# The attention part of a macaron block: GpSimd makes the rows of six batches, and ScalarE, VectorE and TensorE take their work in another order

## The chip, the cores and the metric

The kernel runs as one program on one core of a Trainium2 chip. Its time is device microseconds (us). Beside the time there is a profiled execution, whose trace gives start and duration of the instructions of each engine: PE is TensorE (PEld its weight loads), DVE is VectorE, ACT is ScalarE, POOL is GpSimd, SP is SyncE, which only issues DMAs.

## The reference

Eight batches of 2048 tokens with 256 features pass through a top-1 mixture of 32 experts, an attention-like mixer, and the experts again. Cut to what matters here, the mixer is:

```python
x1 = x + 0.5 * ffn(layernorm(x))
xn = layernorm(x1)
delta, Bs, Cs, residual = split(xn @ W_proj.T, 4)
delta = softplus(delta @ W_delta.T + b_delta)
dA = exp(delta * A1) * B1
dB = cumsum(delta * B1, axis=1)            # along the tokens of a batch
y = dA * sum(xn * Cs) + dB * sum(Cs) + residual * D
x2 = x1 + y
out = x2 + 0.5 * ffn(layernorm(x2))
```

`ffn` sends each token to the expert with the largest of 32 logits, at most 640 tokens to each. So the mixer stage must also choose, for each row of `x2`, an expert and a slot there, and write the row to its slot.

## The kernel before, in words

There are four stages: choices for the first experts (to about 240 us of the trace), the first experts (to about 735 us), the mixer with the choices for the second experts (`attention`, to about 1270 us), and the second experts. Only `attention` is touched.

`attention` walks over 64 pieces n of two tiles of 128 tokens, eight pieces to a batch. Each engine runs a loop over steps S; piece n is handled in step n + lag, with a lag for each kind of work, so the rows of an engine's queue are fixed when the program is built, and every engine takes its own in that order. Semaphores hold the engines together. Two pieces make a unit m (pieces 2m and 2m+1), since softplus, the running sum and the exponential work on 512 columns. The work on unit m, with the lines of the kernel before:

- ScalarE normalises x (L1252); TensorE turns it (L1495); ScalarE rounds it (`x_hi`, L1259) and VectorE takes the rest (`x_lo`, L1376).
- TensorE makes delta (L1506, 12 products a piece) for piece 2m in step 2m+1 and for piece 2m+1 in step 2m+2. There is one PSUM buffer for it, so the delta of the next unit waits until VectorE has read this one in L1383.
- ScalarE computes |z|, exp and log (`softplus`, L1268, L1271, L1273) in step 2m+2; VectorE sums them to softplus (L1383) in step 2m+3.
- ScalarE weights softplus for the running sum (`weight`, L1284) and makes the exponential (`d_a`, L1294) in step 2m+3. VectorE scans one half of the features (L1392) at the end of step 2m+3 and the other half in step 2m+4, and mixes (L1402).
- TensorE adds the transposed result and the residual product in PSUM (`residual`, L1516 and L1522) for piece n in step n+4; VectorE adds them to x (`x_new`, L1410) in step n+5 and takes statistics (L272).
- The new x is turned (L425), its logits computed (L434, L446), and the factors of its second layernorm made on GpSimd (`pool_rstd`, L295 to L305) from VectorE's moments (L282). In step n+9 ScalarE turns each tile of x in place into the row to be stored (`act_base`, L407), and the rows are stored by SP and scattered to their slots by indirect DMAs that GpSimd issues (L373, 16 to a batch).

In the same steps VectorE makes the choices of a batch in seven parts (`tail.post`, numbered 0 to 6, L474 to L528), whose steps stand in POST_AT, counted from the first step of the batch: 0 reads logits, 1 finds the best expert, 2 is a prefix sum, 3 the row's factors, 4 the softmax sum, 5 reads the counts that TensorE made (L455, L456), 6 gives the slots. Once a batch come sums of the whole batch (`a_sums` L1351 and `a_factors` from L1362). A wait in a queue holds everything behind it: ScalarE's `weight` stands at the head of an odd step, before `x_hi`.

Of the kernel before, what the change touches and what calls it, by code (L numbers as in the profile page):

```python
# [58 lines left out]
def apart(eng):  # L59

    eng.sem_inc(PASSED[eng.engine], 1)
# [27 lines left out]
def macaron(nc, x, w_proj0, w_delta_t, w_c, w_c_t, w_r_t, a_vec, b_vec, d_vec, b_delta,  # L89
            w_router, w_gate, w_up, w_down, c_f32, c_bf16, c_u32, out):  # L90
    with ExitStack() as ctx:
# [103 lines left out]
        class Tail:  # L195
# [202 lines left out]

            def act_base(self, act, n):
                t = n // NC  # L400
                act.wait_ge(self.turned.sem, self.turned.at(n + 1))
                act.wait_ge(self.scaled.sem, self.scaled.at(self.group_of[n] + 1))
                apart(act)
                for j in range(CH):
                    k = CH * n % TB + j
                    x_t = self.stream.tile(CH * n + j)
                    ins = act.activation(x_t, x_t, ACT.Identity, bias=self.s2[:, t % RR, k:k + 1],  # L407
                                         scale=self.s1[:, t % RR, k:k + 1])
                ins.then_inc(self.based.sem, 1)
# [663 lines left out]
        def attention():  # L1073
            with ExitStack() as st:
# [32 lines left out]
                          for lo, at in ((0, -9), (TB // 2, -6))]  # L1107
# [28 lines left out]
                POST_AT = [(15, 16, 17, 18, 18, 22, 23) if wide else (15, 16, 17, 18, 18, 21, 21) if t < BATCH - 2  # L1136
                           else (15, 16, 16, 17, 17, 19, 19) if t < BATCH - 1 and hi < TB else (15, 16, 16, 17, 17, 17, 17)
# [18 lines left out]
                def unit(S, lag):  # L1156

                    return [m for m in range(NU // 2) if 2 * m + lag == S]
# [4 lines left out]
                def summed(S):  # L1163
                    return [m for m in range(NU // 2) if 2 * m + (PLUS if m else 0) == S]
# [16 lines left out]
                def gpsimd(pool):  # L1181
# [28 lines left out]
                    for S in range(FIRST, LAST + NC):  # L1210
# [3 lines left out]
                        for g, (lo, hi, step) in enumerate(roots):  # L1214
                            if step == S:
                                a_rstd(g)
                        for u in reversed(range(NC)):
                            for c in parts(S, pairs_at(u)):
                                if 2 * u < CHOICES[c][2] - CHOICES[c][1]:
                                    tail.pool_scatter(pool, c, u, bound)  # L1220

                def scalar(act):
# [75 lines left out]
                    for S in range(FIRST, LAST):  # L1298
# [3 lines left out]
                        for m in unit(S, PLUS):  # L1302
                            weight(m)
# [4 lines left out]
                        for m in unit(S, PLUS):  # L1308
                            d_a(m)
# [9 lines left out]
                        for n in at(S, BASE_AT):  # L1319
                            tail.act_base(act, n)  # L1320
# [4 lines left out]
                def vector(dve):  # L1325
# [61 lines left out]
                    def scan(m, h):  # L1387
# [3 lines left out]
                        start = 0.0 if 2 * m % NC == 0 else CS[:, 1 - m % 2, h, QT - 1:QT]  # L1391
                        ins = dve.tensor_tensor_scan(CS[:, m % 2, h, :], ONE1[:].to_broadcast([P, QT]), CS[:, m % 2, h, :],  # L1392
                                                     start, ALU.mult, ALU.add)
                        if h == HC - 1:
                            ins.then_inc(scanned.sem, 1)
# [21 lines left out]
                    for S in range(FIRST, LAST):  # L1417
# [4 lines left out]
                        for m in unit(S, PLUS + 1):  # L1422
                            scan(m, 1)
                            mix(m)
# [6 lines left out]
                        for m in summed(S):  # L1431
                            softplus(m)
# [12 lines left out]
                        for m in unit(S, PLUS):  # L1445
                            scan(m, 0)
# [5 lines left out]
                def tensor(pe):  # L1452
# [81 lines left out]
                    for S in range(FIRST, LAST):  # L1534
# [5 lines left out]
                        for n in at(S, RES):  # L1540
                            if n % 2 == 1:
                                residual(n)
# [3 lines left out]
                        for n in at(S, RES):  # L1546
                            if n % 2 == 0:
                                residual(n)
# [102 lines left out]
```

## Time and profile before

| what | value |
|---|---|
| median of 3 runs | 1687.61 us (1678.46 to 1687.69) |
| the profiled execution | 1670.63 us, span 1668.8 us |
| mean granted TensorE clock in the span | 0.912 of full speed |
| mixer stage in the trace | about 735 to 1270 us |
| busy in the whole span | TensorE 78%, VectorE 73%, ScalarE 65%, GpSimd 41% |
| writing rows, L407, ScalarE | 256 instructions in both stages, mean 598 ns |

Busy shares are over the whole span with its four unlike stages; what bounds `attention` is read from its own stretch. An engine's wait is put down to the one whose semaphore came last. "issue" is time in which the engine waited for nothing that the profile shows.

### The profile page before, as it was taken

The page shows a single profiled execution, that of the slowest core. Times are in us where ns is not written, and L with a number is a line of the kernel's source. Part 1 is how long each engine was busy: PE and PEld are TensorE (multiplying, and loading weights), DVE is VectorE, ACT ScalarE, POOL GpSimd, SP SyncE. Part 2 cuts the span into 40 slices and gives each one's busy share as a digit, 9 for nine tenths or more (in the row PEclk, how much of TensorE's full clock was granted, in tenths as well). Part 3 has the DMA queues.
Part 4 walks back from the last instruction along what each step waited for, and adds up shares of the span by engine and source line. Part 5 has one row for each costly group of instructions (what it writes and reads, how often), then busy time and mean ns, then how long its engine had stood idle before and what let it go on. Part 6 is the DMA issues. An engine that isn't in the chain of part 4 may idle for free. (4 is left out here: it accounts for less than half of the span.)

```text
span 1668.8 us, 30307 instructions
## 1 busy us (share of the span) xinstructions
PE 1306.7 (78%) x9956; PEld 1218.3 (73%) x9959; DVE 1210.6 (73%) x3146; ACT 1087.7 (65%) x2191; POOL 689.3 (41%) x778
## 2 busy tenths in 40 slices
PE   5434307898888888869988888987634999999997
PEld 4322207888888888858877887886523999999997
DVE  8866615777777787726788888888754777777775
ACT  6645405666665665547988887887533777777774
POOL 0566661333333333322114556554543444344443
PEclk9767558999999999989999999999866999999999
DMA  9868236566555555272101123211114344444541
GB/s 329 313 247 325 82 142 231 180 194 211 175 191 175 177 194 166 71 239 88 39 28 55 49 79 94 91 41 43 59 48 154 113 136 132 149 141 128 157 123 36
DMA packets 149771, 234.68 MB, mean 141 GB/s; under 512 B 24334, under 2 KB 124390, under 8 KB 147568
## 3 DMA queue, kind: packets, MB, share of 16 engines
q1 hardware_dynamic: 121968, 188.24, 34.8%
q0 software_dynamic: 27648, 44.50, 7.8%
q8 instruction: 82, 1.34, 0.3%
q14 instruction: 73, 0.60, 0.1%
HBM read 128.51 MB, written 136.48 MB: 159 GB/s over the span
## 5 line engine op out<-in xcount | busy, mean ns | idle before, releaser
L1034 PE MATMUL ps<-xs,ws 128*128 128x320 f32 x3072 | 470.7, 312 | 2.2 <-issue 2.2
L1034 PEld LDWEIGHTS ps<-xs,ws 128*128 128x128 f32 x3072 | 457.6, 190 | 6.7 <-issue 6.5
L1034 PE MATMUL ps<-ws,hs 128*128 128x256 f32 x1920 | 275.6, 295 | 55.2 <-DVE hs L955 53.3
L859 POOL DMA_INDIRECT slots_and_rows<-x x160 | 162.9, 1018 | 315.1 <-DVE x L976 276.2
L1034 PEld LDWEIGHTS ps<-ws,hs 128*128 128x128 f32 x1920 | 247.2, 195 | 62.1 <-DVE hs L955 59.5
L859 POOL DMA_INDIRECT out<-x x160 | 157.9, 987 | 235.3 <-DVE x L966 149.0
L987 DVE TENSOR_TENSOR hf<-ps,sg 128x320 f32<-128x320 f32 x256 | 124.7, 487 | 121.2 <-ACT sg L919 94.4
L880 ACT CAST xs<-ps 128x512 fp32r<-128x512 f32 (+1 forms) x192 | 98.5, 514 | 158.6 <-PE ps L1027 137.9
L898 ACT ACTIVATE x<-x 128x256 f32<-128x256 f32 x320 | 164.9, 594 | 41.4 <-DMA x<-slots_and_rows 26.9
L373 POOL DMA_INDIRECT slots<-x,slot x128 | 141.7, 1107 | 85.2 <-issue 39.3
L373 POOL DMA_INDIRECT slots_and_rows<-x,slot x128 | 128.8, 1007 | 112.2 <-issue 76.5
L955 DVE TENSOR_TENSOR hs<-hf,hs 128x320 fp32r<-128x320 f32 x256 | 124.9, 488 | 57.9 <-ACT hs L887 50.8
L919 ACT ACTIVATE sg<-ps 128x320 f32<-128x320 f32 x256 | 110.8, 433 | 83.6 <-remote 38.5
L966 DVE SCALAR_TENSOR_TENSOR x<-ps,x 128x256 f32<-128x256 f32 x320 | 141.8, 477 | 9.8 <-PE ps L1034 8.2
L948 DVE TENSOR_TENSOR xs<-ps,xs 128x512 fp32r<-128x512 f32 (+1 forms) x192 | 114.1, 595 | 47.5 <-ACT xs L880 47.5
L407 ACT ACTIVATE x<-x,r 128x256 f32<-128x256 f32 x256 | 140.0, 598 | 0.0
L887 ACT CAST hs<-hf 128x320 fp32r<-128x320 f32 x256 | 117.9, 461 | 31.7 <-DVE hf L987 20.9
L941 DVE TENSOR_TENSOR ws<-wraw,ws 128x512 fp32r<-128x512 f32 x192 | 132.7, 693 | 3.0 <-ACT ws L873 0.7
L425 PE MATMUL ps<-cf,x 128*128 128x128 f32 x512 | 95.5, 319 | 42.7 <-ACT r L390 24.2
L873 ACT CAST ws<-wraw 128x512 fp32r<-128x512 f32 x192 | 117.0, 611 | 16.3 <-DVE slot L528 14.6
L390 ACT COPY r<-ps 128x512 f32<-128x512 f32 x128 | 74.1, 579 | 78.3 <-remote 70.2
L1392 DVE TENSOR_TENSOR_SCAN blank<-a,blank 128x512 f32<-128x512 f32 x64 | 80.9, 1265 | 58.1 <-ACT blank L1284 52.7
(134 smaller groups left out, 2248.5 us busy)
## 6 DMA issues: line engine op xcount, KB each, us to landing
slots<-blank SPq DMA_DIRECT2D x16, 1310.0 KB
slots_and_rows<-blank SPq DMA_DIRECT2D x32, 655.0 KB, 4.1
x<-slots_and_rows SPq DMA_DIRECT2D x31, 655.0 KB
x<-slots SPq DMA_DIRECT2D x31, 655.0 KB
x<-slots_and_rows SPq DMA_DIRECT2D x32, 516.0 KB, 8.9
x<-in_x SPq DMA_DIRECT2D x32, 512.0 KB, 9.0
wraw<-in_w_gate SPq DMA_DIRECT2D x64, 256.0 KB
wraw<-in_w_up SPq DMA_DIRECT2D x64, 256.0 KB
```

The lines of the kernel that those rows point to most:

```text
L373: nc.gpsimd.indirect_dma_start(out=self.places, out_offset=bass.IndirectOffsetOnAxis(ap=self.slot[:, i:i + 1], axis=0), in_=self.rows_of(i ...
L407: ins = act.activation(x_t, x_t, ACT.Identity, bias=self.s2[:, t % RR, k:k + 1], scale=self.s1[:, t % RR, k:k + 1])
L859: nc.gpsimd.indirect_dma_start(out=rows, out_offset=bass.IndirectOffsetOnAxis(ap=factor(e, k, F_ID).bitcast(U32), axis=0), in_=XG[:, e % G ...
L873: act.copy(WS[:, e % 2, 0, 2 * k:2 * k + 2], WRAW[:, 2 * k:2 * k + 2]).then_inc(whi.sem, 1)
L887: act.copy(HS[:, 0, f, SL * c:SL * c + SL], HF[:, m % 2, :]).then_inc(hhi.sem, 1)
L898: ins = act.activation(XN[:, e % 2, k, :], XG[:, e % GR, k, 0:H], ACT.Identity, bias=factor(e, k, F_B), scale=factor(e, k, F_A))
L941: dve.tensor_tensor(WS[:, e % 2, 1, w], WRAW[:, w], WS[:, e % 2, 0, w].bitcast(F32), ALU.subtract).then_inc(wlo.sem, 1)
L948: dve.tensor_tensor(XS[:, 1, :, s], o, XS[:, 0, :, s].bitcast(F32), ALU.subtract).then_inc(xlo.sem, 1)
L955: dve.tensor_tensor(HS[:, 1, f, s], HF[:, m % 2, :], HS[:, 0, f, s].bitcast(F32), ALU.subtract).then_inc(hlo.sem, 1)
L966: ins = dve.scalar_tensor_tensor(y, ps[:, 6 + (NQ * e + q) % 2, j * H:(j + 1) * H], factor(e, k, F_G), y, ALU.mult, ALU.add)
L987: dve.tensor_tensor(HF[:, m % 2, :], ps[:, 3 + 2 * (m % 2), 0:SL], SG[:, m % 2, :], ALU.mult).then_inc(hm.sem, 1)
L1034: ins = pe.matmul(dst, left(a, k), right(b, k), start=(n == 0), stop=(n == len(terms) - 1))
```

## The change

Six things change, all in `attention`:

1. `act_base` for the 48 pieces of batches 0 to 5 becomes `pool_base` on GpSimd, in the same step n+9, between GpSimd's other small work and the scatters. For the last 16 pieces ScalarE still does it, and then waits for the piece before to be done.
2. ScalarE's `weight` moves from the head of the odd step to behind `x_hi` and the copy of the turned x (L390).
3. VectorE's softplus sum moves up, from behind `x_new` and its statistics to right behind `x_lo`.
4. The first half of the scan moves from the end of the odd step to the even step that follows, where both halves are done behind `x_lo`, and then the mix.
5. TensorE's residual of an odd step moves from before the delta products to behind them, as in even steps.
6. The parts of the choices come in odd steps alone (15, 17, 17, 19, 19, 23, 23 in place of 15, 16, 17, 18, 18, 22, 23), but for the last ones.

```diff
+            def pool_base(self, pool, n):
+                t = n // NC
+                pool.wait_ge(self.turned.sem, self.turned.at(n + 1))
+                pool.wait_ge(self.scaled.sem, self.scaled.at(self.group_of[n] + 1))
+                apart(pool)
+                for j in range(CH):
+                    k = CH * n % TB + j
+                    x_t = self.stream.tile(CH * n + j)
+                    ins = nc.gpsimd.tensor_scalar(x_t, x_t, self.s1[:, t % RR, k:k + 1], self.s2[:, t % RR, k:k + 1],
+                                                  ALU.mult, ALU.add)
+                ins.then_inc(self.based.sem, 1)
+
             def act_base(self, act, n):
                 t = n // NC
+                if self.own:
+                    act.wait_ge(self.based.sem, self.based.at(n))
...
-                POST_AT = [(15, 16, 17, 18, 18, 22, 23) if wide else (15, 16, 17, 18, 18, 21, 21) if t < BATCH - 2
+                POST_AT = [(15, 17, 17, 19, 19, 23, 23) if wide else (15, 17, 17, 19, 19, 21, 21) if t < BATCH - 2
...
+                def weighed(S):
+                    return [m for m in range(NU // 2) if 2 * m + (PLUS if m else 2) == S]
+
+                def blended(S):
+                    return [m for m in range(NU // 2) if 2 * m + (PLUS + 1 if m else PLUS) == S]
...
+                        for n in at(S, BASE_AT):
+                            if n < NU - 2 * NC:
+                                tail.pool_base(pool, n)
                         for u in reversed(range(NC)):
...
-                        for m in unit(S, PLUS):
-                            weight(m)
                         for n in soon(S, TURN):
                             x_hi(n)
                         for n in at(S, BACK + 1):
                             tail.act_evac(act, n)
-                        for m in unit(S, PLUS):
+                        for m in weighed(S):
+                            weight(m)
                             d_a(m)
...
                         for n in at(S, BASE_AT):
-                            tail.act_base(act, n)
+                            if n >= NU - 2 * NC:
+                                tail.act_base(act, n)
...
-                        for m in unit(S, PLUS + 1):
-                            scan(m, 1)
+                        for m in summed(S):
+                            softplus(m)
+                        for m in blended(S):
+                            scan(m)
                             mix(m)
...
-                        for m in summed(S):
-                            softplus(m)
...
-                        for m in unit(S, PLUS):
-                            scan(m, 0)
...
-                        for n in at(S, RES):
-                            if n % 2 == 1:
-                                residual(n)
                         for n in soon(S, DELTA):
                             delta(n)
                         counts(S, True)
                         for n in at(S, RES):
-                            if n % 2 == 0:
-                                residual(n)
+                            residual(n)
```

VectorE, an odd step and the even one behind it, in the middle of a batch. Before (L1376 `x_lo`, L1410 `x_new`, L272 statistics, L1383 softplus sum, L1392 scan, L1402 mix, L282 moments):

```order
L1376 TENSOR_TENSOR a<-ps,a 128x512
L1410 TENSOR_TENSOR x<-x,ps 128x2x256
L272 BN_STATS r<-x 128x6 x2
L1383 SCALAR_TENSOR_TENSOR a<-ps,vec,a 128x512 x2
L1392 SCALAR_TENSOR_TENSOR blank<-a,blank 128x512
L1376 TENSOR_TENSOR a<-ps,a 128x512
L1392 SCALAR_TENSOR_TENSOR blank<-a,blank 128x512
L1402 SCALAR_TENSOR_TENSOR a<-a,blank 128x512 x2
L1410 TENSOR_TENSOR x<-x,ps 128x2x256
L272 BN_STATS r<-x 128x6 x2
L282 BN_AGGR r<-r 128x2 x4
```

Now (L1395 `x_lo`, L1402 softplus sum, L1429 `x_new`, L1412 scan, L1421 mix):

```order
L1395 TENSOR_TENSOR a<-ps,a 128x512
L1402 SCALAR_TENSOR_TENSOR a<-ps,vec,a 128x512 x2
L1429 TENSOR_TENSOR x<-x,ps 128x2x256
L272 BN_STATS r<-x 128x6 x2
L1395 TENSOR_TENSOR a<-ps,a 128x512
L1412 SCALAR_TENSOR_TENSOR blank<-a,blank 128x512 x2
L1421 SCALAR_TENSOR_TENSOR a<-a,blank 128x512 x2
L1429 TENSOR_TENSOR x<-x,ps 128x2x256
L272 BN_STATS r<-x 128x6 x2
L282 BN_AGGR r<-r 128x2 x4
```

The softplus sum has passed `x_new` and the statistics, and these with the next `x_lo` now stand between it and the scans.

TensorE, an odd step, before (L1495 turn, L1516 and L1522 residual, L1506 delta, L446 logits):

```order
L1495 MATMUL ps<-cf,a 128x128 x4
L1516 MATMUL ps<-cf,a 128x128 x4
L1522 MATMUL ps<-wa,a 128x256 x12
L1506 MATMUL ps<-a,wa 128x256 x12
L446 MATMUL ps<-cf,r 128x128
```

Now (L1512 turn, L1523 delta, L1533 and L1539 residual, L460 logits):

```order
L1512 MATMUL ps<-cf,a 128x128 x4
L1523 MATMUL ps<-a,wa 128x256 x12
L1533 MATMUL ps<-cf,a 128x128 x4
L1539 MATMUL ps<-wa,a 128x256 x12
L460 MATMUL ps<-cf,r 128x128
```

The residual has gone behind the delta products, which need VectorE's softplus sum of the same step.

GpSimd, an odd step in the middle of the stage, before and now (L295 to L305 factors, L373 scatters; L407 is now the new `pool_base`):

```order
L295 TENSOR_SCALAR r<-r 128x4
L296 TENSOR_SCALAR r<-r 128x4
L300 TENSOR_TENSOR r<-r,cf 128x4
L304 TENSOR_SCALAR r<-r 128x4
L305 TENSOR_TENSOR r<-r 128x4
L373 DMA slots<-x,slot 20480x262 x2
```

```order
L295 TENSOR_SCALAR r<-r 128x4
L296 TENSOR_SCALAR r<-r 128x4
L300 TENSOR_TENSOR r<-r,cf 128x4
L304 TENSOR_SCALAR r<-r 128x4
L305 TENSOR_TENSOR r<-r 128x4
L407 TENSOR_SCALAR x<-x,r 128x256 x2
L373 DMA slots<-x,slot 20480x262 x2
```

Two instructions of 256 columns stand in each step between the factors and the scatters.

## Rows read from the trace of the kernel before

**Rows 1.** Stretches: length, then busy us of PE, PEld, DVE, ACT, POOL, PE clock, DMA.
```profile
964.17:1023.07 58.90, 51.21 (x434) 46.30 (x433) 48.53 (x107) 49.94 (x85) 31.82 (x45) 1.00 0.27 81
846.22:1140.87 294.65, 256.32 (x2158) 231.65 (x2157) 242.59 (x526) 248.74 (x423) 145.82 (x202) 1.00 0.20 63
1140.87:1206.43 65.56, 45.05 (x351) 39.53 (x349) 53.51 (x134) 41.50 (x68) 30.69 (x35) 0.87 0.14 48
```

**Rows 2.** Timeline, VectorE, sums of softplus: start us, us, line, operation.
```profile
964.17 1.39 DVE L1383 SCALAR_TENSOR_TENSOR a<-ps,vec,a 128x512 f32<-128x512 f32 x2
...
980.08 1.40 DVE L1383 SCALAR_TENSOR_TENSOR a<-ps,vec,a 128x512 f32<-128x512 f32 x2
...
992.16 1.39 DVE L1383 SCALAR_TENSOR_TENSOR a<-ps,vec,a 128x512 f32<-128x512 f32 x2
...
1005.82 1.40 DVE L1383 SCALAR_TENSOR_TENSOR a<-ps,vec,a 128x512 f32<-128x512 f32 x2
...
1023.07 1.39 DVE L1383 SCALAR_TENSOR_TENSOR a<-ps,vec,a 128x512 f32<-128x512 f32 x2
```

**Rows 3.** Waits of VectorE in 964.17:1023.07: us in total, times, longest us.
```profile
DVE blank L1392 <- ACT blank L1284: 5.5, 3, 1.9
DVE blank L1392 <- issue: 1.8, 1, 1.8
```

**Rows 4.** Timeline, VectorE, choices in a batch.
```profile
1017.73 0.66 DVE L479 SCALAR_TENSOR_TENSOR r<-r,cf 128x512 f32<-128x512 f32 x1
...
1020.33 0.68 DVE L1376 TENSOR_TENSOR a<-ps,a 128x512 fp32r<-128x512 f32 x1
...
1035.29 0.65 DVE L508 TENSOR_REDUCE r<-r 128x16 f32<-128x512 f32 x1
...
1036.87 0.68 DVE L1376 TENSOR_TENSOR a<-ps,a 128x512 fp32r<-128x512 f32 x1
```

**Rows 5.** Timeline, all engines, two pairs from 921.18.
```profile
921.18 1.39 DVE L1383 SCALAR_TENSOR_TENSOR a<-ps,vec,a 128x512 f32<-128x512 f32 x2
...
929.65 0.62 PE L1516 MATMUL ps<-cf,a 128*128 128x128 f32 x4 [0.55 <-DVE x L1410]
...
931.74 0.69 DVE L1410 TENSOR_TENSOR x<-x,ps 128x512 f32<-128x512 f32 x1 [0.25 <-PE ps L1522]
...
933.24 1.39 DVE L1383 SCALAR_TENSOR_TENSOR a<-ps,vec,a 128x512 f32<-128x512 f32 x2
...
940.44 1.69 PE L1506 MATMUL ps<-a,wa 128*128 128x256 f32 x12
...
944.66 1.06 ACT L1273 ACTIVATE a<-a 128x1024 f32<-128x1024 f32 x1
```

**Rows 6.** The same timeline, TensorE inside the first pair.
```profile
922.72 1.67 PE L1506 MATMUL ps<-a,wa 128*128 128x256 f32 x12 [0.16 <-DVE a L1383]
...
925.30 0.63 PE L425 MATMUL ps<-cf,x 128*128 128x128 f32 x4 [0.80 <-ACT r L390]
...
927.43 1.67 PE L1506 MATMUL ps<-a,wa 128*128 128x256 f32 x12
...
931.63 0.64 PE L434 MATMUL ps<-r,wr 128*32 128x128 f32 x16
```

**Rows 7.** Waits of GpSimd in 964.17:1023.07.
```profile
POOL r L295 <- DVE r L282: 17.0, 3, 6.4
```

**Rows 8.** Single GpSimd lines: duration ns min/median/max, first and last start, forms.
```profile
L1207 POOL TENSOR_TENSOR a<-a x14: 203/205/1213, 737.9 to 1089.7; 128x8 f32<-128x8 f32 x14
...
L664 POOL MEMSET blank<- x1: 2281/2281/2281, 0.7 to 0.7; 128x2620 f32 x1
```

**Rows 9.** Timeline, VectorE and GpSimd at 891 us.
```profile
891.22 1.28 DVE L1392 TENSOR_TENSOR_SCAN blank<-a,blank 128x512 f32<-128x512 f32 x1 [1.81 <-ACT blank L1284]
...
891.28 1.21 POOL L1207 TENSOR_TENSOR a<-a 128x8 f32<-128x8 f32 x1 [0.18 <-POOL a L1203]
```

**Rows 10.** Waits of VectorE in 1140.87:1206.43, the largest.
```profile
DVE blank L1392 <- ACT blank L1284: 4.8, 3, 1.8
```

More of the change, by code:

```diff
@@ L1135, in attention @@
                 SPREAD = [t < BATCH - 3 for t, lo, hi in CHOICES]
-                POST_AT = [(15, 16, 17, 18, 18, 22, 23) if wide else (15, 16, 17, 18, 18, 21, 21) if t < BATCH - 2
-                           else (15, 16, 16, 17, 17, 19, 19) if t < BATCH - 1 and hi < TB else (15, 16, 16, 17, 17, 17, 17)
+                POST_AT = [(15, 17, 17, 19, 19, 23, 23) if wide else (15, 17, 17, 19, 19, 21, 21) if t < BATCH - 2
+                           else (15, 17, 17, 19, 19, 19, 19) if t < BATCH - 1 and hi < TB else (15, 16, 16, 17, 17, 17, 17)
                            for wide, (t, lo, hi) in zip(SPREAD, CHOICES)]
@@ L1154, in soon @@
                     return [n for n in range(NU) if n + lag - (3 if n < 2 else 0) == S]
-                def unit(S, lag):
-                    return [m for m in range(NU // 2) if 2 * m + lag == S]
+                def weighed(S):
+                    return [m for m in range(NU // 2) if 2 * m + (PLUS if m else 2) == S]
+                def blended(S):
+                    return [m for m in range(NU // 2) if 2 * m + (PLUS + 1 if m else PLUS) == S]
                 def rounded(S):
@@ L1163, in summed @@
                 def summed(S):
-                    return [m for m in range(NU // 2) if 2 * m + (PLUS if m else 0) == S]
+                    return [m for m in range(NU // 2) if 2 * m + (PLUS if m else 1) == S]
                 def sync(sp):
@@ L1385, in softplus, with scan @@
                         ins.then_inc(softplus_done.sem, 1)
-                    def scan(m, h):
+                    def scan(m):
                         dve.wait_ge(weighted.sem, weighted.at(m + 1))
@@ L1390, in scan @@
                         apart(dve)
[L1391 to L1395, printed above, removed]
+                        for h in range(HC):
+                            start = 0.0 if 2 * m % NC == 0 else CS[:, 1 - m % 2, h, QT - 1:QT]
+                            ins = dve.tensor_tensor_scan(CS[:, m % 2, h, :], ONE1[:].to_broadcast([P, QT]),
+                                                         CS[:, m % 2, h, :], start, ALU.mult, ALU.add)
+                        ins.then_inc(scanned.sem, 1)
                     def mix(m):
```

## The prediction, made before the changed kernel had run

> **What bounds the kernel now.** I read the stretches first, since the whole span mixes four stages. From 846 to 1141 us the mixer stage repeats itself: a batch of eight pieces takes 58.9 us, five times over, at a granted clock of 1.00 [rows 1]. In such a batch TensorE is busy 51.2 us, ScalarE 49.9, VectorE 48.5 and GpSimd 31.8. No engine is full, so what counts is the order in which they wait for each other.
>
> Next the timeline of VectorE. I take the start of the softplus sum L1383 as a mark, called P here, one in each odd step. The four pairs of steps of a batch take 15.91, 12.08, 13.66 and 17.25 us [rows 2]. The waits tell what is in each of them: VectorE stands 5.5 + 1.8 = 7.3 us in a batch before the first scan, until ScalarE has weighted what VectorE has just summed [rows 3]. That is 1.83 us in each pair. In the 12.08 us pair there are no choices; it also has 0.25 us before `x_new`, as the same pair has one batch earlier [rows 5]. So VectorE's own work in a pair is 12.08 - 1.83 - 0.25 = 10.0 us, and choices and batch sums add 15.91 - 11.83 = 4.08, 13.66 - 11.83 = 1.83 and 17.25 - 11.83 = 5.42 us. **VectorE's work plus its wait for the weighting bounds the stage**, 4 x 10.0 + 11.3 + 7.3 + 0.25 = 58.9.
>
> **The weighting wait goes** (edits 2, 3 and 4 together). Behind the sum now stand `x_new`, statistics and the next `x_lo`, some 2.1 us of VectorE's own work and more where choices stand there; ScalarE weights in that time. The 7.3 us are gone. If nothing else were late, a batch would take 58.9 - 7.3 - 0.25 = 51.35 us.
>
> **What is late next.** ScalarE's log, which the sum needs. Today the sum stands behind `x_new` and the statistics, and the log is there before it. Now it is asked for 1.50 us earlier in the step (931.74 to 933.24 [rows 5]). I follow two chains.
>
> First the one over TensorE's residual. Let X be the start of an even step's residual, which waits for `x_new`. From P to X it is 929.65 - 921.18 = 8.47 us today [rows 5]; 1.83 of waiting leaves it and 1.50 enters it, which gives 8.14 plus the choices between. From X, TensorE works through its queue to the end of the delta products of the next even step, at 940.44 + 1.69 = 942.13, and ScalarE's log ends at 944.66 + 1.06 = 945.72 [rows 5]: 16.07 us after X, and 0.14 for the hand-over makes 16.2. So P to X to the P after next is 8.14 + 16.2 = 24.3 us plus choices, where VectorE's own work is 20.0.
>
> Second, the one that moving the odd residual makes longer (edit 5). The delta products of an odd step wait for the sum: they start 1.54 us after P [rows 5, 6]. To the end of the even step's delta products, at 927.43 + 1.67 = 929.10, it is 6.38 us, of which 0.80 is a wait [rows 6]. The residual, 929.65 to 931.63, 1.98 us [rows 5, 6], now stands between. With 3.59 us for ScalarE's three operations (942.13 to 945.72) and 0.14 a pair takes at least 1.54 + 5.58 + 1.98 + 3.59 + 0.14 = 12.8 us. That is 0.75 more than a light pair has today.
>
> **Choices in odd steps** (edit 6). The same work comes in other pairs. The best expert's part takes 1020.33 - 1017.73 = 2.60 us and parts 3 and 4 take 1036.87 - 1035.29 = 1.58 [rows 4]. From step 7 to step 1 of the batch come parts 5, 6, 0 and the first sum: 1.83 + 5.42 - 2.60 = 4.65. From 1 to 3 come parts 1 and 2 and the factors: 2.60 + 4.08 - 1.58 = 5.10. From 3 to 5 comes 1.58, from 5 to 7 nothing. The longest way through a batch is then VectorE for the two heavy pairs and the first chain for the light ones: 14.65 + 15.10 + (8.14 + 1.58) + 16.2 = **55.7 us**. (Two light pairs by the second chain are 25.6 against 25.9, the same.) The gain is 3.2 us a batch, not 7.3: the light pairs give back what the heavy ones win.
>
> **Rows on GpSimd** (edit 1). ScalarE loses 96 operations; it is busy 49.9 of 58.9 us [rows 1] and waits itself, so this alone is worth nothing to the sum. GpSimd gets 16 in a batch. The trace has no such operation on it. From below: 8 columns take 205 ns, and the long fill 2281 ns for 2620 columns, 0.87 ns a column [rows 8], so 0.205 + 248 x 0.00087 = 0.42 us. From above: 1.21 us, the one time that a small operation met a scan [rows 8, 9]. I take 0.6, because ScalarE's rows for the same tile are 598 ns. GpSimd waits 17.0 us in a batch for VectorE's moments [rows 7], so 58.9 - 17.0 = 41.9 us are taken; with 9.6 it is 51.5, and still below 55.7. It would be full at 0.86 us for each. What covers the cost is that wait; without it the scatters and the second factors would come late.
>
> **Collisions on VectorE.** GpSimd's 1.21 us operation began 0.06 us after a scan and ended with it [rows 9]; elsewhere it took 0.205. The trace shows GpSimd delayed, and shows no VectorE instruction delayed; by these rows alone VectorE pays nothing and the sum would be 6 us lower. The Trainium skill (SBUF — State Buffer, section "Who interferes with whom") says that a VectorE instruction with two SBUF inputs contends with a GpSimd instruction that reads SBUF, and that whichever begins first keeps the other out for its whole length. The trace agrees on GpSimd's side (1.21 us for 0.205); by that rule VectorE pays too.
>
> Scans and mixes fill about 3.9 us of a pair of 13.9, or 28%, so if VectorE were held up by the whole of each row operation that falls there, it would lose 16 x 0.28 x 0.6 = 2.7 us a batch. The ends are 0 and 2.7; I take 1.0, since in the light pairs VectorE now waits anyway.
>
> **The rest.** Before 846 us there are seven pairs with nearly no choices: by 12.8 against 12.08 four or so of them lose 0.75 each, less a little waiting that is there today; I take +2, with 0 and +5 as ends. In the last four pairs, 65.6 us [rows 1], 4.8 us and more of weighting waits go [rows 10] and choices no longer stand in even steps; I take -5. The drain after 1206 us, the experts and the first stage keep their instructions: 0. DMAs keep their number; the stores wait for GpSimd's rows instead of ScalarE's, in the same step, with a ring of six batches as cover.
>
> **Sum:** 5 x (-3.2) + 6 x 1.0 + 2 - 5 = **-13 us**. Against the profiled execution that is 1670.6 - 13 = 1657.6 us. The three timed runs lie higher, with a median of 1687.6, and my forecast is made on them: 1687.6 - 13 = **1675 us**.
>
> **Rivals.**
> *VectorE alone bounds it.* If the log is there in time in light pairs (ScalarE is free of 16 operations of 598 ns a batch), a batch takes 51.35 us: 5 x -7.55 - 6.6 = -44 us, **1643 us**. For it: a free ScalarE can begin at once when delta is done. Against it: at the chain's end it already did so, and TensorE's 12.48 us from X to the end of delta (929.65 to 942.13) are nearly all work. Chance 0.17.
> *The collisions take it.* Each row operation that falls on scans or mix holds VectorE up for its whole length, a little over 2.7 us a batch of a gain of 3.2; 5 x -3.2 + 6 x 2.9 + 2 - 5 = -2 us, **1686 us**. Chance 0.13. For it: the 1.21 us operation [rows 9]. Against: in two pairs of four VectorE waits anyway. This is what the rule of the Trainium skill's page SBUF — State Buffer, cited above, would make of it.
> *GpSimd becomes the bound, and the kernel slower.* Its queue is in order: factors, rows, scatters. With 1.2 us for each row operation, collisions in it, it needs 41.9 + 19.2 = 61.1 us a batch, 2.2 more than today. Then ScalarE's normalisation (L1252), which takes factors that GpSimd made one step earlier, waits, and with it TensorE: 6 x 2.2 = +13 us, **1701 us**; with 1.4 us each it is 64.3 and +32, 1720 us. It decides from 0.86 us (the gain shrinks) and from 1.06 us (slower than today). For it: the one row of 1.21 us, and the scatters that stand in the same queue. Against: a GpSimd operation of 205 ns when nothing meets it [rows 8]. Chance 0.20.
> *The chains above hold*, 1662 to 1685 us, chance 0.50; of it 0.25 lies under -17 us.
>
> **How the numbers follow.** The predicted time is that of the likeliest case, 1675 us. The range takes in the 1.0 of collisions from both ends and most of the first and third rival: 1646 to 1700. One per cent is 17 us. Faster by more: 0.17 + 0.25 = 0.42. Slower by more asks for over 1.25 us a row operation or collisions on both engines: 0.13. Within 1%: 0.45.
>
> **What would show it.** In the profile after, the wait before the scan is gone, and a wait of the softplus sum for ScalarE's log stands at about 4 us a batch, all of it in the light pairs. Batches come every 55 to 57 us. GpSimd's row operations are near 0.6 us and it still waits for VectorE's moments some 4 us a batch. I am wrong if the log is never waited for, if GpSimd never waits, if GpSimd's row operation is above 0.9 us, or if VectorE's scans grow longer or start late with no semaphore to blame.

## The result and the profile after

| what | before | changed |
|---|---|---|
| median of 10 runs each, side by side | 1680.75 us | 1713.46 us (1703.47 to 1725.59) |
| ratio to before, 95% interval | 1 | **1.0191** (1.0158 to 1.0223) |
| profiled execution | 1670.63 us, span 1668.8 | 1707.78 us, span 1706.0 |
| mean granted TensorE clock | 0.912 | 0.900 |
| one batch of the mixer stage | 58.9 us | 65.7 us |

The kernel is 1.9% slower, 32.7 us in the medians, where -13 us was forecast. In the profiled executions the span grew by 37.2 us. The stretches of the changed kernel answer to [rows 1]; the columns are the same: length, busy us of PE, PEld, DVE, ACT, POOL, PE clock, DMA.

```profile
748.45:845.69 97.24, 88.00 (x716) 81.57 (x716) 68.88 (x142) 75.14 (x122) 29.25 (x63) 0.98 0.22 73
845.69:1174.08 328.39, 263.49 (x2155) 241.39 (x2155) 246.76 (x525) 213.19 (x344) 201.57 (x281) 0.95 0.18 57
1174.08:1241.12 67.04, 45.53 (x361) 40.76 (x361) 56.06 (x138) 41.33 (x68) 28.48 (x35) 0.90 0.13 45
```

The five repeating batches take 328.39 us where they took 294.65, +33.7. VectorE is busy only 4.2 us more in them, so they are lost to waiting. The last four pairs take 1.5 us more. The stretch from the first P to the five batches takes 1.8 us less (97.24 against 99.00 from 747.22 to 846.22). The other 3.7 us stand outside: 1.2 before the first P, which comes at 748.45 and not at 747.22, and 2.5 behind the last. So the answer lies inside one batch.

The timeline of VectorE, sums of softplus (the mark P), one batch from 910.71, answers to [rows 2]: start us, us, engine, line, operation, and in brackets the wait before it.

```profile
910.71 1.40 DVE L1402 SCALAR_TENSOR_TENSOR a<-ps,vec,a 128x512 f32<-128x512 f32 x2
...
925.98 1.40 DVE L1402 SCALAR_TENSOR_TENSOR a<-ps,vec,a 128x512 f32<-128x512 f32 x2
...
938.59 1.41 DVE L1402 SCALAR_TENSOR_TENSOR a<-ps,vec,a 128x512 f32<-128x512 f32 x2 [0.87 <-ACT a L1292]
...
951.74 1.41 DVE L1402 SCALAR_TENSOR_TENSOR a<-ps,vec,a 128x512 f32<-128x512 f32 x2 [1.28 <-ACT a L1292]
...
976.05 1.40 DVE L1402 SCALAR_TENSOR_TENSOR a<-ps,vec,a 128x512 f32<-128x512 f32 x2
```

Three pairs come nearly as forecast: 15.27 us (step 1 to 3, forecast 15.10), 12.61 and 13.15 (two light ones, together 25.76, forecast 25.9). The light ones wait 0.87 and 1.28 us for ScalarE's log (L1292), as foreseen. The pair from step 7 to step 1 of the next batch takes **24.31 us**, where 14.65 was forecast. The waits of VectorE in the five batches say what is in it; they answer to [rows 3]: us in total, times, longest us.

```profile
DVE r L488 <- PE ps L460: 32.7, 5, 7.1
DVE a L1370 <- PE ps L1488: 19.3, 6, 4.2
DVE a L1402 <- ACT a L1292: 13.0, 10, 1.8
DVE blank L1412 <- ACT blank L1303: 6.0, 5, 1.3
...
DVE blank L1412 <- issue: 0.9, 1, 0.9
```

The wait before the scan has shrunk from 7.3 to 1.4 us a batch: 6.0 us for the weighting (L1303) and 0.9 put down to "issue", in five. In its place stand two waits for TensorE, once a batch each: part 0 of the choices (L488) for logits that TensorE turns in L460, 6.5 us, and the copy of the batch sums (L1370) for TensorE's last product of them (L1488), 3.0 us. (The row of L1370 counts six waits: its longest, 4.2 us, ends at 845.21, just before the five batches. The other five are 15.1 us together.)

Now TensorE in the same stretch, its three largest waits:

```profile
PE ps L1533 <- DVE x L1429: 27.0, 17, 2.7
PE ps L448 <- DVE r L528: 24.4, 5, 5.1
PE ps L1512 <- DVE a L1395: 7.6, 9, 1.4
```

The second row is new: the raw logits L448 (L434 before) wait once a batch for VectorE's L528, the read of the counts, which is part 5 of the choices. The timeline of all engines inside the 24.31 us pair shows the circle:

```profile
949.00 1.67 PE L1539 MATMUL ps<-wa,a 128*128 128x256 f32 x12
...
951.74 1.41 DVE L1402 SCALAR_TENSOR_TENSOR a<-ps,vec,a 128x512 f32<-128x512 f32 x2 [1.28 <-ACT a L1292]
...
954.56 0.67 DVE L528 TENSOR_TENSOR r<-r,ps 128x512 f32<-128x512 bf16 x1
...
955.29 0.83 PE L448 MATMUL ps<-r,wr 128*32 128x128 f32 x16 [4.62 <-DVE r L528]
...
959.64 1.68 PE L1523 MATMUL ps<-a,wa 128*128 128x256 f32 x12
...
963.01 0.27 PE L460 MATMUL ps<-cf,r 128*128 128x128 f32 x1
...
964.27 0.69 DVE L488 TENSOR_REDUCE r<-ps 128x16 f32<-128x512 f32 x1 [6.64 <-PE ps L460]
...
975.57 0.56 DVE L1370 COPY a<-ps 128x386 f32<-128x386 f32 x1 [2.73 <-PE ps L1488]
```

TensorE ends the residual of step 22 at 950.67 and is to make the raw logits of that step. The counts of the batch lie in the same PSUM bank as the raw logits, so the program makes L448 of that step wait until VectorE has read them. Edit 6 moved this read from step 22 to step 23, where it stands behind the softplus sum, `x_new` and the statistics. These run from 951.74 to 954.56. TensorE stands still for 4.62 us, and behind L448 in its queue stand the delta products and the logits of step 23. VectorE, which has meanwhile done its part of step 23, stands at L488 for those same logits until 964.27. **TensorE waits for a read that was put one step too late, and VectorE then waits for what TensorE could not do in the meantime.**

Part of the price is TensorE's clock. The windows around its pause, same columns as above:

```profile
946.44:950.67 4.23, 3.74 (x31) 3.35 (x29) 3.74 (x10) 3.42 (x6) 3.55 (x5) 1.00 0.39 128
950.67:955.29 4.62, 0.00 (x1) 0.01 (x1) 3.37 (x7) 1.04 (x1) 3.73 (x8) 1.00 0.01 0
955.29:959.29 4.00, 4.00 (x29) 3.28 (x30) 2.24 (x7) 1.26 (x3) 3.14 (x6) 0.57 0.18 63
```

After a pause in which TensorE did nothing, the granted clock is 0.57 of full speed in the next 4.00 us, so for most of them at the lower level of 1.2 GHz. In the other four batches it is 0.50 to 0.59 behind pauses of 4.82 to 5.12 us. The same instructions, from the raw logits to the next turn, take 2.39 us in the experiment `e4_rows_on_scalar`, where TensorE does not pause there. That makes 1.6 us on top of the 4.62 in the batch shown. Over the five batches TensorE is busy 7.2 us longer than before (263.49 against 256.32) for the same products.

### The profile page after: what moved, and what is told of

Read it like the earlier page. It is cut to its first block, busy times and chain, and to the rows that moved or that the text cites. A ratio compares the mean times of both kernels' runs of the same rounds, so it can differ in the third digit from the quotient of the medians.

```text
span 1706.0 us, 30287 instructions
## 1 busy us (share of the span) xinstructions
PE 1324.5 (78%) x9956; PEld 1237.7 (73%) x9959; DVE 1215.4 (71%) x3146; ACT 1044.9 (61%) x2095; POOL 750.4 (44%) x874
## 4 chain that ended last, share of the span: by engine, by line
PE 47%; DVE 17%; another core or an unknown queue 11%; ACT 9%; issue 8%; SPq 4%; DMA 1%; POOL 1%; ACTq 0%; DVEq 0%; POOLq 0%
PE ps L1048 30%; PE ps L1041 4%; PE ps L1539 3%; DVE blank L1412 3%; PE ps L1523 3%; PE ps L1486 2%; ACT x L912 2%; DVE a L1402 2%; DVE a L1421 2%; DVE r L272 2%; DVE hs L969 1%; DVE hf L1001 1%; DVE x L1429 1%; PE ps L439 1%
## 5 line engine op out<-in xcount | busy, mean ns | idle before, releaser
L373 POOL DMA_INDIRECT slots_and_rows<-x,slot x128 | 127.7, 997 | 115.1 <-issue 74.1
L373 POOL DMA_INDIRECT slots<-x,slot x128 | 136.2, 1064 | 85.9 <-DVE slot L542 36.4
L969 DVE TENSOR_TENSOR hs<-hf,hs 128x320 fp32r<-128x320 f32 x256 | 124.9, 488 | 56.9 <-ACT hs L901 54.3
L448 PE MATMUL ps<-r,wr 128*32 128x128 f32 x1024 | 56.4, 349 | 97.4 <-ACT r L397 62.1
L390 ACT COPY r<-ps 128x512 f32<-128x512 f32 x128 | 74.6, 582 | 76.0 <-remote 74.5
L439 PE MATMUL ps<-cf,x 128*128 128x128 f32 x512 | 101.0, 334 | 19.2 <-ACT r L390 9.6
L448 PEld LDWEIGHTS ps<-r,wr 128*32 128x32 f32 x1024 | 32.9, 134 | 113.2 <-ACT r L390 66.4
```

Of the source, the lines that this page charges most:

```text
L373: nc.gpsimd.indirect_dma_start(out=self.places, out_offset=bass.IndirectOffsetOnAxis(ap=self.slot[:, i:i + 1], axis=0), in_=self.rows_of(i ...
L439: ins = pe.transpose(ps[:, self.bt[n % len(self.bt)], o:o + P], self.stream.tile(CH * n + j)[:, h * P:(h + 1) * P], IDENT)
L969: dve.tensor_tensor(HS[:, 1, f, s], HF[:, m % 2, :], HS[:, 0, f, s].bitcast(F32), ALU.subtract).then_inc(hlo.sem, 1)
```

## The experiments

Theory A, after this reading: the read of the counts in step 23 costs the whole loss, through TensorE's raw logits. Rival B: GpSimd's row operations cost it, through contention or a late GpSimd. Theory C, formed later: what then keeps the heavy pair above its forecast are two more waits for TensorE, of the batch sums and of part 0. The absolute time differs between the sessions of measurement (before takes 1625 us in that of the first four experiments and 1678 us in the later ones), so only ratios to the kernel before in the same session, and times per batch, are compared. Time per batch is the stretch of the same five batches, from P to P, divided by five, in the one profiled execution of each kernel.

| kernel | ratio to before | 95% interval | us a batch |
|---|---|---|---|
| before | 1 | | 58.9 |
| the change | 1.0191 | 1.0158 to 1.0223 | 65.7 |
| `e1_read22` | 0.9975 | 0.9941 to 1.0009 | 59.6 |
| `e2_before_read23` | 1.0127 | 1.0064 to 1.0190 | 63.2 |
| `e4_rows_on_scalar` | 0.9953 | 0.9920 to 0.9986 | 58.1 |
| `e5_sum_late` | 0.9977 | 0.9945 to 1.0008 | 60.0 |
| `e6_before_rows_gpsimd` | 1.0033 | 1.0009 to 1.0056 | 59.6 |
| `e7_sums_behind` | 0.9964 | 0.9941 to 0.9986 | 58.1 |
| `e8_sums_logits` | **0.9853** | 0.9817 to 0.9888 | **54.7** |
| `e9_same_rows_on_gpsimd` | 0.9927 | 0.9902 to 0.9953 | 57.0 |
| `e10_logits_only` | 0.9909 | 0.9884 to 0.9933 | 56.9 |
| `e11_rows_gpsimd_two_numbers` | 0.9934 | 0.9917 to 0.9952 | 58.7 |

### One number back: the counts are read in step 22

```diff
-                POST_AT = [(15, 17, 17, 19, 19, 23, 23) if wide else ...
+                POST_AT = [(15, 17, 17, 19, 19, 22, 23) if wide else ...
```

> The changed kernel with one number put back: VectorE reads the counts (part 5) in step 22 again, not in step 23. Theory A (a wait turned round: TensorE's raw logits of step 22 wait for this read, since both use one PSUM bank, and the change put the read a step behind them): the heavy pair of a batch falls from 24.2 to about 14.7 us, a batch from 65.5 to about 56, and the time by 5 x 9.6 = 48 us, to about 1665 us or 0.99 of before. Theory B (GpSimd's row operations, 784 ns in the mean and up to 2474, hold VectorE up): nothing that B prices is touched, the time stays within 5 us of 1713.

Measured: 1621.49 us against 1625.24, ratio 0.9975 (0.9941 to 1.0009), 59.6 us a batch. One number takes back the loss: the ratio goes from 1.0191 to 0.9975, and a batch gets 6.1 us shorter, which is 6.1 of the 6.8 us that it had lost. Theory A had expected more, 56 us a batch and a ratio of 0.99. The waits of VectorE in its five batches, 803.04 to 1101.00:

```profile
DVE a L1370 <- PE ps L1488: 20.8, 6, 4.2
DVE r L488 <- PE ps L460: 8.5, 5, 2.3
DVE blank L1412 <- ACT blank L1303: 5.3, 5, 1.3
DVE a L1402 <- ACT a L1292: 4.4, 6, 1.2
```

L488 waits 1.7 us a batch instead of 6.5. The wait for the batch sums stays: 16.6 us in the five batches, since here too the row's sixth wait (4.23 us, to 802.57) lies ahead of them. With all six edits and the one repair the kernel is no measurable amount faster than before, so something else takes what the weighting gives.

### The same number alone, put into the kernel before

```diff
-                POST_AT = [(15, 16, 17, 18, 18, 22, 23) if wide else ...
+                POST_AT = [(15, 16, 17, 18, 18, 23, 23) if wide else ...
```

> The kernel before with that one number alone changed: part 5 in step 23. Theory A: TensorE's raw logits (L434) wait about 3.6 us for VectorE's read L514 once in each of five batches, and the logits and all behind them come late; 3 to 6 us a batch, so 15 to 30 us slower than before. Theory B: no change, since no row operation is on GpSimd.

Measured: 1645.59 us against 1625.24, ratio 1.0127 (1.0064 to 1.0190), 63.2 us a batch. Nothing else of the change is in it. The two largest waits of TensorE in its five batches, 800.58 to 1116.62:

```profile
PE ps L434 <- DVE r L514: 18.7, 5, 3.8
PE ps L1516 <- DVE x L1410: 15.9, 15, 1.3
```

The first row, 3.7 us a batch, is the one that the change has at L448 with 4.9. It costs 4.3 us a batch here and 6.1 with the other edits, and 20.35 us in the median, where 15 to 30 were expected. The pause is 1.1 us a batch longer with the other edits, and what makes the remaining 0.7 us was not followed. So the moved read makes TensorE wait and the kernel slower, with the other edits and without them. It is not everything, as theory A says: with the read in its place 0.7 us a batch of the loss stay, and the wait before the scans, 1.5 us a batch in `e1_read22` for 7.3 before, has made no batch shorter.

### All rows back on ScalarE

```diff
                         for n in at(S, BASE_AT):
-                            if n < NU - 2 * NC:
+                            if n < 0:
                                 tail.pool_base(pool, n)
...
-                            if n >= NU - 2 * NC:
-                                tail.act_base(act, n)
+                            tail.act_base(act, n)
```

(beside the number of the first experiment; ScalarE's wait for GpSimd's rows goes too)

> The first kernel of this call (part 5 in step 22) with all rows made by ScalarE again, none by GpSimd. It prices the move of the rows by itself. Theory A with the collisions as forecast (1.0 us a batch): 0 to 6 us faster than with the rows on GpSimd, as ScalarE has room for 16 operations of 598 ns in a batch of 56 us. Theory B: far faster, by 30 us or more. If ScalarE's queue is the limit instead (rows ahead of x_hi), it is slower than with the rows on GpSimd.

Measured: 1617.38 us against 1625.24, ratio 0.9953 (0.9920 to 0.9986), 58.1 us a batch, 1.5 less than with the rows on GpSimd. VectorE's scans, in the five batches, first with the rows on GpSimd, then on ScalarE (line, operation, count, busy us, mean ns, idle before and its releasers):

```profile
L1412 DVE TENSOR_TENSOR_SCAN blank<-a,blank 128x512 f32<-128x512 f32 x40 | 50.3, 1299 | 7.6 <-ACT blank L1303 5.3 <-issue 2.3
```

```profile
L1409 DVE TENSOR_TENSOR_SCAN blank<-a,blank 128x512 f32<-128x512 f32 x40 | 48.4, 1253 | 6.1 <-ACT blank L1301 6.1
```

A scan is 46 ns longer on average, 0.4 us a batch. Rival B is real, but 1.5 us and not 6; 4.1 us in the median are inside the 0 to 6 that were expected. The heavy pair of this kernel shows what is left, VectorE from 955.25:

```profile
955.25 1.41 DVE L1399 SCALAR_TENSOR_TENSOR a<-ps,vec,a 128x512 f32<-128x512 f32 x2
...
960.47 0.69 DVE L486 TENSOR_REDUCE r<-ps 128x16 f32<-128x512 f32 x1 [1.53 <-PE ps L458]
...
971.77 0.56 DVE L1367 COPY a<-ps 128x386 f32<-128x386 f32 x1 [2.72 <-PE ps L1485]
972.24 1.40 DVE L1399 SCALAR_TENSOR_TENSOR a<-ps,vec,a 128x512 f32<-128x512 f32 x2
```

and TensorE from 960.17, where the batch sums are made:

```profile
960.17 0.27 PE L458 MATMUL ps<-cf,r 128*128 128x128 f32 x1
...
967.20 0.63 PE L1530 MATMUL ps<-cf,a 128*128 128x128 f32 x4 [2.51 <-DVE x L1426]
...
971.35 0.38 PE L1485 MATMUL ps<-a 128*128 128x129 f32 x2
```

The pair takes 16.99 us, 4.25 of it waiting. (Part 5 stands in the pair before it now.) VectorE wants at 960.47 - 1.53 = 958.94 the logits that TensorE makes at 960.17, at the end of the same step. In the next step TensorE's residual waits 2.51 us for `x_new` and the last product of the batch sums ends at 971.73, while VectorE has stood before its copy since 969.05. Before the change the same copy (L1351, at 1021.10) stood right behind `x_lo` too, and did not wait. This gave theory C.

### The softplus sum back behind `x_new`

```diff
-                        for m in summed(S):
-                            softplus(m)
                         for m in blended(S):
...
                             tail.dve_stats(dve, n)
+                        for m in summed(S):
+                            softplus(m)
...
+                        for n in at(S, RES):
+                            if n % 2 == 1:
+                                residual(n)
                         for n in soon(S, DELTA):
```

(on top of the number of the first experiment; even residuals stay behind the delta products)

> The first kernel of this call with edits 3 and 5 undone as well: the softplus sum behind x_new and its statistics, the odd residual ahead of the delta products. The chain of waits puts light pairs at about 12.0 us in place of 12.7, since the residual is out of the way from the sum to the log, and a wait of about 1.1 us for the weighting comes back in them: a batch of 54.2 us for 55.7, 5 to 10 us faster than the first kernel. If instead the wait for the weighting comes back in full (1.8 us each pair) it is as fast as the kernel before or slower.

Measured: 1620.30 us against 1625.24, ratio 0.9977 (0.9945 to 1.0008), 60.0 us a batch: no gain, and the 54.2 us that were expected are missed by 5.8. The order of sum and residual is not what holds the kernel. The wait for the log did go: no such wait over 0.1 us is left in the five batches. But only one of the two light pairs is short. In the batch from 916.93 the pairs take 15.25, 12.50, 14.21 and 18.29 us, where `e4_rows_on_scalar` takes 15.20, 12.62, 13.15 and 16.99; the third has a wait of 1.35 us before its scan, and in the last the copy of the batch sums waits 4.2 us (19.3 in the five batches, 3.9 each). The longest pair of this kind takes 18.95 us.

### Batch sums later

```diff
-                        for a in batches(S, 1):
-                            a_sums(a)
                         for m in summed(S):
                             softplus(m)
+                        for a in batches(S, 1):
+                            a_sums(a)
...
-                        for a in batches(S, 1):
-                            sums(a)
                         for n in soon(S, DELTA):
                             delta(n)
+                        for a in batches(S, 1):
+                            sums(a)
```

(on top of `e4_rows_on_scalar`)

> Rows on ScalarE and part 5 in step 22, as in e4_rows_on_scalar, and the copy of the batch sums (a_sums) goes behind the softplus sum on VectorE, with TensorE's product of them behind the delta products. Theory C (what is left of the forecast's 14.65 us for the heavy pair is a wait of that copy for TensorE's last gram product, 2.7 us with the softplus sum and TensorE's delta queued behind it): a batch falls from 57.95 to about 55.3 us, the time by some 13 us, to 0.987 of before. Rival D (the pair is as long as TensorE's own queue makes it, and the wait only shows that): the batch stays at 57.5 to 58 us and another wait takes its place.

Measured: 1670.54 us against 1677.68, ratio 0.9964 (0.9941 to 0.9986), 58.1 us a batch, the same as without it. Taken alone, this half of theory C is wrong: it had expected 55.3 us, and its rival D that another wait takes the place. The copy now waits 1.4 us a batch where it waited 2.7, and the sum ahead of it comes sooner, but the other wait is untouched (L486, 1.7 us a batch), and scans wait 2.2 us a batch, 1.0 more than in `e4_rows_on_scalar`. All waits of VectorE but those for its own work come to 32.7 us in the five batches, in both kernels.

### Batch sums later and part 0 in step 16

```diff
-                POST_AT = [(15, 17, 17, 19, 19, 22, 23) if wide else ...
+                POST_AT = [(16, 17, 17, 19, 19, 22, 23) if wide else ...
```

(on top of the one before)

> The same with part 0 of the choices in step 16 in place of 15, since in step 15 VectorE waited 1.5 us for the logits that TensorE makes in that step. Theory C: another 1 to 1.5 us a batch, some 54 us, 0.983 of before. Rival D: nothing, or slower, since part 0 then stands in an even step between statistics and x_lo, where TensorE waits for VectorE: +0.5 us a batch.

Measured: 1651.91 us against 1677.68, ratio **0.9853** (0.9817 to 0.9888), 54.7 us a batch. This is the version that beats both kernels. Its waits in the five batches, 853.33 to 1126.97:

```profile
DVE blank L1409 <- ACT blank L1301: 6.2, 8, 1.2
DVE a L1399 <- ACT a L1290: 4.9, 5, 1.2
...
DVE r L486 <- PE ps L458: 2.3, 1, 2.3
```

The waits for TensorE are gone but for one of 2.3 us in five batches. Expected were some 54 us and 0.983. The heavy pair is split: from 948.95 to 961.51 it is 12.56 us, and the next takes 15.89.

### Part 0 in step 16 without the batch sums

(The number of the diff above on top of `e4_rows_on_scalar`.)

> Rows on ScalarE and part 5 in step 22, as in e4_rows_on_scalar, with part 0 in step 16 as in e8_sums_logits, but the copy of the batch sums where it was. e7_sums_behind moved the copy alone and left the batch at 58.0 us, e8_sums_logits moved both and came to 54.1. Theory E (VectorE's wait for the logits of its own step, with x_lo and the scans behind it, is the whole of it): this is as fast as e8_sums_logits, a batch of some 54 us, 0.985 of before. Theory F (both waits hold the pair, and each is taken over by the other): the copy still waits for the gram product, the batch stays at 56.5 to 58 us, 0.993 of before.

Measured: 1660.56 us against 1677.56, ratio 0.9909 (0.9884 to 0.9933), 56.9 us a batch. So part 0 alone gives 1.2 us a batch, the batch sums alone 0.0, both 3.4: **together they pay more than the sum of each alone**. (The expectation has 54.1 us for `e8_sums_logits`; over the same five batches it is 54.7.) With part 0 moved, the copy of the batch sums still waits 1.7 us a batch, as theory F has it, and the scans wait 2.1 where they waited 1.2; when both are moved, one wait of 2.3 us in five batches is left of the two, and the scans wait 1.6. So a gain at one wait is taken back in part by the scans. TensorE's clock goes with it: for the same products it is busy 258.2 us in five batches of `e7_sums_behind` and 256.3 here, at a granted clock of 0.97 and 0.98, against 252.0 and 249.4 at 1.00 and 0.99 in `e4_rows_on_scalar` and `e8_sums_logits`. How much of the missing gain is the clock's was not separated.

### What GpSimd's rows cost

In the kernel before, edit 1 alone (`pool_base` for the first 48 pieces, as in the diff of the change):

> The kernel before with edit 1 alone: rows of six batches on GpSimd, every other order untouched. ScalarE waits 6.4 us a batch for VectorE there, so its relief is worth nothing; the collisions cost 0 to 2.7 us a batch: 0 to 15 us slower, 6 by my forecast of 1.0 a batch, 1.004 of before. If rows on GpSimd by themselves explained the slowdown of the changed kernel, it would be 30 us slower.

Measured: 1684.25 us against 1677.68, ratio 1.0033 (1.0009 to 1.0056), 59.6 us a batch, +0.6. The 6.6 us in the median are near the 6 that were expected.

In the best version, the rows of the first 48 pieces on GpSimd again:

> The kernel of e8_sums_logits with the rows of six batches on GpSimd. It prices the move of the rows in an order in which the sums no longer stall. If GpSimd's row operations delay VectorE as in e1_read22 against e4_rows_on_scalar (59.6 against 58.1 us a batch, pairs of 12.6 and 15.2 growing to 14.0 and 15.4), it is 5 to 8 us slower than e8_sums_logits. If ScalarE's relief counts once the sums are out of the way, it is faster than e8_sums_logits.

Measured: 1665.03 us against 1677.68, ratio 0.9927 (0.9902 to 0.9953), 57.0 us a batch, 2.3 more than `e8_sums_logits`, and 13.1 us in the median, where 5 to 8 were expected.

In the change with two numbers, part 0 in step 16 and part 5 in step 22, and everything else as it is:

```diff
-                POST_AT = [(15, 17, 17, 19, 19, 23, 23) if wide else ...
+                POST_AT = [(16, 17, 17, 19, 19, 22, 23) if wide else ...
```

> The changed kernel with two numbers of the table put elsewhere and nothing more: part 5 in step 22 and part 0 in step 16. By E it stands to e10_logits_only as e9_same_rows_on_gpsimd stands to e8_sums_logits, 0.7% slower: 0.992 of before. By F it is no faster than e1_read22: 0.997.

Measured: 1667.56 us against 1677.56, ratio 0.9934 (0.9917 to 0.9952), 58.7 us a batch, 1.7 more than `e10_logits_only`. This fits the 0.992 that theory E gave and not the 0.997 of theory F: part 0 alone helps here too, by 0.9 us a batch against `e1_read22`. **Two numbers turn the change from 1.9% slower into 0.7% faster.**

The rows on GpSimd never pay, in four pairs of kernels: +0.6, +1.5, +2.3 and +1.7 us a batch. The price is higher where VectorE waits less. Only a part of it is seen in longer instructions: scans go from 1256 to 1309 ns and mixes from 748 to 755 between `e8_sums_logits` and `e9_same_rows_on_gpsimd`, 8 of each in a batch, about 0.5 us. In the same two kernels the copy of the batch sums, which does not wait in the one, waits 1.4 us a batch in the other, for something that the view can't name:

```profile
DVE a L1370 <- remote: 7.0, 4, 1.8
```

Another part goes with TensorE. With the rows on GpSimd its products in the five batches take 6.0 us longer in this pair (255.4 against 249.4, at a granted clock of 0.98 against 0.99), 5.9 in `e1_read22` against `e4_rows_on_scalar` (257.9 and 252.0, 0.98 and 1.00) and 6.4 in `e11_rows_gpsimd_two_numbers` against `e10_logits_only` (262.7 and 256.3, 0.95 and 0.98), so 1.2 to 1.3 us a batch. In the kernel before, where the price is 0.6, they take 0.3 us longer, at 1.00 both times. Whether the lower clock makes the price or follows from TensorE's waits is not shown.

## Why the prediction was wrong

**What bounds the kernel, and that the weighting wait goes: right.** The 7.3 us are 1.4 now, and the light pairs wait for the log. A wait of 4 us a batch was forecast for the log and 2.6 measured.

**The step that failed is "Choices in odd steps".** Its sentence "the same work comes in other pairs" took the parts as work of VectorE alone. For the pair from step 7 to step 1 it gave 14.65 us; 24.31 came. The excess of 9.66 us is, but for 0.3, the two waits in that pair, 6.64 and 2.73.
- The larger one comes mostly from moving part 5 from step 22 to 23. The prediction asked what VectorE waits for, and not who waits for VectorE. Two lines of TensorE's loop ahead of `pe_raw` name the read:

```python
for c in parts(S, [n + 1 for n in COUNT_AT]):
    pe.wait_ge(tail.cread.sem, tail.cread.at(c + 1))
```

  COUNT_AT is 21, so raw logits wait in step 22 for what part 5 raises. The trace of before could not show it as a wait, since the read was always done in time, and the order of the instructions on each engine does not show it either. The price: 6.1 us a batch (`e1_read22`), 30.4 us (328.39 - 297.96) against a loss of 33.7 in the five batches. With the read in its place 1.7 of the 6.5 us of this wait are left.
- The smaller is not owed to that read. With the read in its place the pair takes 16.99 us in `e4_rows_on_scalar`, where VectorE's own share is 12.7 us, without part 5. Both waits, for logits of the same step and for the batch sums, are absent before; the reading that fits is that VectorE now reaches its reads of PSUM sooner than TensorE has written them. Moving both later takes them away (`e8_sums_logits`). A forecast that removes a wait from one engine has to look at all that this engine reads next; this one looked at the chains to the log alone.

**The longest way through a batch, 55.7 us:** the terms for the other three pairs held, within 0.2 us each or together, in the batch shown; in one of the five the light pairs take 14.12 and 12.92 us. With both orders mended and the rows on GpSimd a batch takes 57.0 us (`e9_same_rows_on_gpsimd`) where 55.7 and 1.0 for collisions were forecast. That is near by luck in part: its heavy pairs take 12.4 and, in four batches of five, 17.5 us, not 14.65 and 15.10.

**Rows on GpSimd:** forecast 0.6 us each. All 96 of them (duration ns min, median, max; first and last start):

```profile
L407 POOL TENSOR_SCALAR x<-x,r x96: 545/555/2474, 788.4 to 1152.0; 128x256 f32<-128x256 f32 x96
```

The median fits; the mean is 784 ns. The timeline, though, has pairs of them that take 3.44 us where 1.10 is usual, beside VectorE's scans, two of which take 2.73 us there instead of 2.45:

```profile
943.33 2.73 DVE L1412 TENSOR_TENSOR_SCAN blank<-a,blank 128x512 f32<-128x512 f32 x2 [1.24 <-ACT blank L1303]
943.89 3.44 POOL L407 TENSOR_SCALAR x<-x,r 128x256 f32<-128x256 f32 x2
```

GpSimd is not full. Between 910.71 and 976.05 it still waits for moments, which answers to [rows 7]:

```profile
POOL r L295 <- DVE r L282: 13.1, 2, 9.1
```

The rival that GpSimd becomes the bound gave the right sign by the wrong mechanism. **Collisions:** forecast 1.0 us a batch between 0 and 2.7. The whole price of the rows is 0.6 to 2.3, and 1.5 for the change with its read mended; TensorE's longer products are in it, so the part of the collisions alone isn't known. As a size for the rows the 1.0 was a little low and the range right. It was also thought that a free ScalarE brings nothing, which holds: taking 16 operations a batch from it never shows as a gain.

**The rest:** +2 forecast ahead of the five batches, -1.8 measured. In the last four pairs -5 forecast and +1.5 measured; one of these pairs takes 21.57 us, with a wait of 3.3 us for the log. With the read mended these four pairs take 61.0 us (1101.00 to 1161.95 in `e1_read22`), 4.6 less than before, near the forecast. Why the 21.57 us pair depends on it was not followed. The rival in which VectorE alone bounds the kernel has a term of -6.6 us for which the prediction shows no working.

In the prediction's own list of what would prove it wrong, nothing named TensorE. Slower by over 1% had a chance of 0.13, for slow rows on GpSimd or collisions.

## What to carry to other kernels

When work is moved to a later step, list every wait in the program on the semaphore that it raises, and compare the step of each waiter with the new step; a read of a shared PSUM buffer is work that somebody waits for, even if the trace shows no wait today. When a wait is taken from an engine, follow it to its next read of another engine's result, and move that too. Try two such moves together before giving up either: one alone gave 0 and 1.2 us a batch, both gave 3.4.

## What the runs showed of the hardware

A GpSimd `tensor_scalar` on 128x256 float32 in place, with two scalars for each partition, takes 555 ns in the median, a little less than ScalarE's 598 ns for the same tile, and up to 2474 ns beside VectorE. In the case at 943.33 both sides are longer: two row operations by 2.34 us and two scans by 0.28; the mix behind them takes 1.64 us for two instead of 1.42. The Trainium skill (SBUF — State Buffer, section "Who interferes with whom") has the instruction that starts first keep the other out for its whole length. On GpSimd's side the trace agrees: the row operations, which began 0.56 us after the scans, end 1.27 us after them. On VectorE's side a scan is 38 to 54 ns longer on average in the four pairs of kernels and not by a whole row operation, while a row operation is 784 ns on average and 555 in the median, so most of the lengthening is GpSimd's.

Letting TensorE stand for 4.62 us cost 1.6 us more after it, since the granted clock was 0.57 in the next 4.00 us. A stall of TensorE can cost more than its length. Its length alone does not tell: in `e4_rows_on_scalar` a wait of 2.51 us is followed by 4.00 us at a clock of 1.00, in `e5_sum_late` one of 2.60 us by 2.00 us at 0.79 and 2.00 us at 0.50.
